# A two-layer transformer with adaptive layer norm: the residual x held on chip, norm and projection stages as plain three-stage sequences

### What does this kernel compute?

```python
def _layernorm(x, axis=-1, eps=1e-05):
    m = jnp.mean(x, axis=axis, keepdims=True)
    v = jnp.var(x, axis=axis, keepdims=True)
    return (x - m) / jnp.sqrt(v + eps)
...
    mod = (_silu(L1_c) @ L1_wmod).reshape(L1_c.shape[0], 6, 1, -1)
    sa, ca, ga, sb, cb, gb = (mod[:, 0], mod[:, 1], mod[:, 2], mod[:, 3], mod[:, 4], mod[:, 5])
    ga = (2 * (ga >= 0) - 1) * jnp.maximum(jnp.abs(ga), 0.25)
    gb = (2 * (gb >= 0) - 1) * jnp.maximum(jnp.abs(gb), 0.25)
    h = _layernorm(x, axis=-1) * (1 + ca) + sa
    x = x + ga * _L1_attn_ref(h, ...)     # 16 heads of 8; q and k divided by their L2 norm
    h = _layernorm(x, axis=-1) * (1 + cb) + sb
    x = x + gb * _L1_ffn_ref(h, ...)      # two layers: attention in windows of 64 (8 heads of 64), gated MLP
    return x
```

### Which lines change?

All of x is loaded once at the start into a tile that stays (`g.x`, 8 batches x 512 x 128), and every stage reads and writes it there; the loads of x in the projections, the attentions, the gate, the combine, the local input and the local layers, and the stores of x, are gone. Both projections, the gate and the local input (and the VectorE part of the combine) are plain sequences of steps in place of loops: step `it` works on the norm's first half of batch `it + 2`, its second half of `it + 1`, and the projection of `it`; in the projections the last split parts of `it - 1` come with it. For that h, the variance and the reciprocal deviation have two slots; the variance goes to bank 0, so that the mean of a batch waits for the epsilon of the one before. The repetition over columns goes: the spread takes the one column with a stride of zero as its weights. In projection 1 the copy of the spread norms goes from VectorE to ScalarE, and in the gate the copy of the turned tokens too.

In the diff below, removed lines of the old stage functions, which stand above, are mostly left out.

```diff
+    g.x = g.sb("x_all", [P, B, N])
...
                              (cT[:, :, :], ins["cT"]), (wmod[:, :, :], ins["wmod"])):
                 sp.dma_start(dst, src).then_inc(ld, 16)
+            for b in range(B):
+                sp.dma_start(g.x[:, b, :], ins["xT"][b]).then_inc(g.x_loaded[b], 16)
...
-def norm_load(g, sp, m, slot, x):
-    sp.dma_start(g.xn[:, slot, :], x).then_inc(g.ns[f"x_loaded{slot}"], 16)
-def norm_mean(g, pe, m, slot):
+def norm_mean(g, pe, m, b):
     s = g.ns
-    pe.wait_ge(s[f"x_loaded{slot}"], m * 8 + (16 - 8 * slot))
-    pe.wait_ge(s["xc"], m)
-    pe.matmul(g.bank[0][:, :], g.mean_w[:, :], g.xn[:, slot, :], start=True, stop=True).then_inc(s["mean"], 1)
-def norm_center(g, dve, m, slot):
+    pe.wait_ge(s["veps"], m)
+    pe.matmul(g.bank[0][:, :], g.mean_w[:, :], g.x[:, b, :], start=True, stop=True).then_inc(s["mean"], 1)
+def norm_center(g, dve, m, b):
     s = g.ns
     dve.wait_ge(s["mean"], m + 1)
-    if not isinstance(m, int) or m:
+    if m >= 2:
         dve.wait_ge(s["xh"], m - 1)
-    dve.tensor_tensor(g.xnc[:, slot, :], g.xn[:, slot, :], g.bank[0][:, :], ALU.subtract).then_inc(s["xc"], 1)
...
 def norm_variance(g, pe, m):
     s = g.ns
     pe.wait_ge(s["sq"], m + 1)
-    pe.wait_ge(s["xh"], m)
     for c in range(CH):
-        mm = pe.matmul(g.bank[1][:, c:c + 1], g.sq[:, c * P:(c + 1) * P], g.mean_w[:, 0:1],
+        mm = pe.matmul(g.bank[0][:, c:c + 1], g.sq[:, c * P:(c + 1) * P], g.mean_w[:, 0:1],
                        start=True, stop=True, skip_group_check=True)
     mm.then_inc(s["var"], 1)
...
 def norm_epsilon(g, dve, m):
     s = g.ns
     dve.wait_ge(s["var"], m + 1)
-    dve.wait_ge(s["rstd"], m)
-    dve.tensor_scalar(g.nvar[:, :], g.bank[1][:, 0:CH], LN_EPS, None, ALU.add).then_inc(s["veps"], 1)
+    if m >= 2:
+        dve.wait_ge(s["rstd"], m - 1)
+    dve.tensor_scalar(g.nvar[:, m % 2, :], g.bank[0][:, 0:CH], LN_EPS, None, ALU.add).then_inc(s["veps"], 1)
...
 def norm_power(g, pool, m):
     s = g.ns
     pool.wait_ge(s["veps"], m + 1)
+    if m >= 2:
+        pool.wait_ge(s["rstd_psum"], m - 1)
+    pool.tensor_tensor(g.nrstd[:, m % 2, :], g.nvar[:, m % 2, :], g.minus_half[:, 0:CH], ALU.pow)\
+        .then_inc(s["rstd"], 1)
 def norm_spread(g, pe, m):
     s = g.ns
+    pe.wait_ge(s["rstd"], m + 1)
+    pe.wait_ge(s["xh"], m)
     for c in range(CH):
+        mm = pe.matmul(g.bank[1][:, c * P:(c + 1) * P], g.nrstd[:, m % 2, c:c + 1].broadcast_to([P, P]),
+                       g.ident[:, :], start=True, stop=True, skip_group_check=True)
     mm.then_inc(s["rstd_psum"], 1)
+def norm_scale(g, dve, m):
     s = g.ns
     dve.wait_ge(s["rstd_psum"], m + 1)
     dve.wait_ge(s["h"], m)
+    dve.tensor_tensor(g.xh[:, :], g.xnc[:, m % 2, :], g.bank[1][:, :], ALU.mult).then_inc(s["xh"], 1)
+def norm_finish(g, dve, m, scale, shift, col):
+    s = g.ns
     dve.wait_ge(s["xh"], m + 1)
+    dve.tensor_scalar(g.h[:, m % 2, :], g.xh[:, :], g.mod[:, scale, col:col + 1], g.mod[:, shift, col:col + 1],
+                      ALU.mult, ALU.add).then_inc(s["h"], 1)
+def project(g, layer):
     nc, s = g.nc, g.ps
     lo, hi = B * layer, B * (layer + 1)
...
+            def mean(it):
                 if layer == 0:
+                    pe.wait_ge(g.x_loaded[it], 16)
+                norm_mean(g, pe, it + base, it - lo)
+            def project_turned(it, m):
+                if m == 0:
+                    pe.wait_ge(g.ns["h"], it + base + 1)
+                if it:
+                    pe.wait_ge(s["ra"] if m % 2 == 0 else s["rb"], it * 2 - 1 + m // 2)
+                pe.matmul(g.bank[2 + m][:, :], g.wq[:, 0, m, :], g.h[:, it % 2, :],
+                          start=True, stop=True).then_inc(s["qk_psum"], 1)
+            def project_qk(it):
+                pe.wait_ge(g.ns["h"], it + base + 1)
+                pe.wait_ge(s["rot"], it * 2 - 2)
+                for w in range(2):
+                    pe.matmul(qk_bank(it, w)[:, :], g.wq[:, 1, w, :], g.h[:, it % 2, :],
+                              start=True, stop=True).then_inc(s["qk_psum"], 2)
+            def project_v(it):
                 pe.wait_ge(s["v_kept"], it)
                 for c in range(CH):
+                    mm = pe.matmul(g.bank[6][:, c * C:(c + 1) * C], g.h[:, it % 2, c * P:(c + 1) * P],
                                    g.wq[:, layer, 4 if layer == 0 else 2, :], start=(c == 0), stop=True,
                                    skip_group_check=True)
                 mm.then_inc(s["v_psum"], 1)
+            def sum_squares(it):
+                pe.wait_ge(s["l2_sq"], (it - lo) * 2 + 2)
+                pe.wait_ge(s["l2_copied"], (it - lo) * 2)
+                for w in range(2):
+                    for c in range(CH):
+                        mm = pe.matmul(g.bank[7][:, CH * w + c:CH * w + c + 1], g.ra[:, w, c * P:(c + 1) * P],
+                                       g.ones_w[:, 0:1], start=True, stop=True, skip_group_check=True)
+                mm.then_inc(s["l2_sums"], 1)
+            def spread_norms(it, w):
+                if w == 0:
+                    pe.wait_ge(s["l2_inv"], it - lo + 1)
+                else:
+                    pe.wait_ge(s["l2_copied"], (it - lo) * 2 + 1)
+                for c in range(CH):
+                    at = CH * w + c
+                    mm = pe.matmul(g.bank[7][:, c * P:(c + 1) * P], g.l2inv[:, at:at + 1].broadcast_to([P, P]),
+                                   g.ident[:, :], start=True, stop=True, skip_group_check=True)
+                mm.then_inc(s["l2_psum"], 1)
+            for it in steps:
+                if layer == 0:
+                    if inside(it):
+                        project_turned(it, 0)
+                        project_turned(it, 1)
+                    if inside(it + 1):
+                        norm_spread(g, pe, it + 1 + base)
+                    if inside(it + 2):
+                        mean(it + 2)
+                    if inside(it):
+                        project_turned(it, 2)
+                        project_turned(it, 3)
+                    if inside(it + 2):
+                        norm_variance(g, pe, it + 2 + base)
+                    if inside(it):
+                        project_v(it)
+                else:
+                    if inside(it + 1):
+                        norm_spread(g, pe, it + 1 + base)
+                    if inside(it):
+                        sum_squares(it)
+                    if inside(it + 2):
+                        mean(it + 2)
+                    if inside(it):
+                        project_v(it)
+                        spread_norms(it, 0)
+                    if inside(it + 1):
+                        project_qk(it + 1)
+                    if inside(it + 2):
+                        norm_variance(g, pe, it + 2 + base)
+                    if inside(it):
+                        spread_norms(it, 1)
         @block.scalar
         def _(act):
+            def square_qk(it):
+                for w in range(2):
+                    act.wait_ge(s["qk_psum"], it * 4 + 2 * w + 2)
+                    act.wait_ge(s["l2_sums"], it - lo)
+                    act.activation(g.ra[:, w, :], qk_bank(it, w)[:, :], ACT.Square).then_inc(s["l2_sq"], 1)
+            def copy_norms(it, w):
+                act.wait_ge(s["l2_psum"], (it - lo) * 2 + w + 1)
+                act.wait_ge(s["rot"], it * 2 + w - 1)
+                act.activation(g.rb[:, w, :], g.bank[7][:, :], ACT.Copy).then_inc(s["l2_copied"], 1)
+            def first_part(it, w):
+                act.wait_ge(s["rot"], it * 2 + w + 1)
+                act.wait_ge(g.parts_stored[it % 2], it // 2 * 2 * PARTS * 16)
+                act.activation(g.parts[:, it % 2, w, 0, :], g.qk[:, 2 * (it % 2) + w, :], ACT.Copy)\
+                   .then_inc(s["part1"], 1)
+            def second_part(it, w):
+                act.wait_ge(s["res1"], it * 2 + w + 1)
+                act.activation(g.parts[:, it % 2, w, 1, :], g.res[:, w, :], ACT.Copy).then_inc(s["part2"], 1)
+            for it in steps:
+                if inside(it - 1):
+                    second_part(it - 1, 0)
+                    second_part(it - 1, 1)
                 if layer == 0:
+                    if inside(it):
+                        first_part(it, 0)
+                    if inside(it + 2):
+                        norm_square(g, act, it + 2 + base)
+                    if inside(it):
+                        first_part(it, 1)
+                else:
+                    if inside(it + 2):
+                        norm_square(g, act, it + 2 + base)
+                    if inside(it):
+                        copy_norms(it, 0)
+                    if inside(it + 1):
+                        square_qk(it + 1)
+                    if inside(it):
+                        copy_norms(it, 1)
+                        first_part(it, 0)
+                        first_part(it, 1)
...
         @block.gpsimd
         def _(pool):
             def power(it):
```

(233 more changed lines are left out.)

284 lines of the change are left out of this document (48 added, 236 removed).

### What did one profiled run look like?

How to read it: one execution, slowest core, us unless ns; L and a number is a source line. 1 busy time by engine, 2 the same in 40 slices (tenths; PEclk the granted TensorE clock), 3 DMA queues, 4 the chain that set the end, 5 groups by cost and what they waited for, 6 DMA issues and landing times. The chain is left out here.

```text
span 2390.1 us, 43220 instructions
## 1 busy us (share of the span) xinstructions
PE 1863.2 (78%) x12868; PEld 967.4 (40%) x12868; DVE 1444.4 (60%) x2490; ACT 1159.5 (49%) x2802; POOL 919.2 (38%) x1067
## 2 busy tenths in 40 slices
PE   3649998994528445539999998648999999999996
PEld 2324444432416334422222222324555555555552
DVE  2646777642401224337888885236888888888882
ACT  0216566550003111105777777006776777777672
POOL 2423444441140343220111110126666767666660
PEclk9868899875559766658999999559999999999996
DMA  1211222212023311111222222221111111111110
GB/s 58 86 59 64 77 86 91 72 63 89 16 64 99 97 56 49 39 66 57 89 92 89 81 85 69 73 89 31 40 37 34 43 35 38 40 53 36 38 50 20
DMA packets 95916, 146.47 MB, mean 61 GB/s; under 512 B 13776, under 2 KB 48595, under 8 KB 95568
## 3 DMA queue, kind: packets, MB, share of 16 engines
q1 hardware_dynamic: 93776, 141.17, 18.5%
q0 software_dynamic: 2048, 4.16, 0.6%
HBM read 80.57 MB, written 49.28 MB: 54 GB/s over the span
## 5 line engine op out<-in xcount | busy, mean ns | idle before, releaser
L932 DVE TENSOR_REDUCE M_sb<-banks 128x1 f32<-128x512 f32 (+3 forms) x1024 | 538.8, 581 | 199.5 <-PE banks L732 114.7
L818 ACT ACTIVATE probs_sb<-banks 128x512 f32<-128x512 f32 (+3 forms) x1024 | 474.5, 520 | 240.9 <-PE banks L758 236.7
L729 PE MATMUL banks<-K_sb,Q_sb 72*128 72x512 bf16 (+3 forms) x1024 | 371.2, 368 | 82.3 <-DMA K_sb<-qk_dram 49.6
L758 PE MATMUL banks<-Q_sb,K_sb 75*128 75x512 bf16 (+3 forms) x1024 | 357.5, 356 | 3.2 <-ACT probs_sb L818 2.9
L773 PE MATMUL banks<-probs_sb,V_sb 128*32 128x512 f32 (+3 forms) x2048 | 248.7, 556 | 8.6 <-issue 4.8
L729 PEld LDWEIGHTS banks<-K_sb,Q_sb 72*128 72x128 bf16 x1024 | 103.0, 101 | 357.9 <-DVE M_sb L932 213.0
L1795 ACT ACTIVATE l_p_sb<-banks,l_nb_sb,l_inv_sb 128x128 f32<-128x128 f32 x512 | 228.0, 465 | 12.4 <-DVE l_nb_sb L1967 12.2
L1873 POOL TENSOR_TENSOR l_inv_sb<-l_clip_sb,l_minus_half_sb 128x16 f32<-128x16 f32 x64 | 186.2, 2910 | 58.7 <-DVE l_clip_sb L1942 56.9
L1881 POOL TENSOR_TENSOR l_pn_sb<-l_p_sb,l_rs_sb 128x512 f32<-128x512 f32 x128 | 150.0, 1172 | 147.0 <-DVE l_rs_sb L1973 145.5
L243 ACT ACTIVATE sq_sb<-xc_norm_sb 128x512 f32<-128x512 f32 x32 | 20.1, 629 | 321.4 <-DVE xc_norm_sb L236 321.4
L1866 POOL TENSOR_TENSOR l_ts_sb<-l_t_sb 128x1024 f32<-128x1024 f32 x64 | 153.3, 2396 | 42.1 <-DVE l_t_sb L1921 24.9
(11 more groups left out here) (206 smaller groups left out, 3592.2 us busy)
## 6 DMA issues: line engine op xcount, KB each, us to landing
Q_sb<-qk_dram SPq DMA_DIRECT2D x192, 96.0 KB
o_dram<-osum_sb SPq DMA_DIRECT2D x64, 256.0 KB, 4.0
l_vs_sb<-l_vt_sb SPq DMA_DIRECT2D x112, 128.0 KB, 2.3
qk_dram<-parts_sb SPq DMA_DIRECT2D x96, 128.0 KB
K_sb<-qk_dram SPq DMA_DIRECT2D x32, 288.0 KB
x_norm_sb<-x SPq DMA_DIRECT2D x24, 256.0 KB, 2.7
spack_sb<-o_dram SPq DMA_DIRECT2D x16, 256.0 KB, 3.6
opack_sb<-o_dram SPq DMA_DIRECT2D x16, 256.0 KB, 3.7
```

The lines of the kernel that those rows point to most:

```text
L729: mm = pe.matmul(out[:, 0:width], g.Q[0:RK, slot, h, k * P:(k + 1) * P], g.K[0:RK, slot, hk(h), 0:width], start=True, stop=not causal)
L758: pe.matmul(SB[ring % 3][:, t0:N], g.K[0:RM, q, hk(h), k * P:(k + 1) * P], g.Q[0:RM, q, h, t0:N], start=True, stop=True).then_inc(s["b_sco ...
L818: act.activation(g.probs[:, k, h, t0:N], SB[ring % 3][:, t0:N], ACT.Exp, scale=scale)\
L932: dve.reduce_max(g.M[:, u % 2, k, h:h + 1], SA[ring % 3][:, 0:width], AX.X, negate=True)\
```

### How fast was the old version?

| | us |
|---|---|
| median of 3 runs | 2399.97 |
| lowest, highest | 2394.66, 2402.62 |
| the profiled execution | 2391.83 |
| its span in the trace | 2390.1 |
| TensorE (PE) busy | 1863.2, 78% of the span |
| VectorE (DVE) busy | 1444.4, 60% |
| ScalarE (ACT) busy | 1159.5, 49% |
| GpSimd (POOL) busy | 919.2, 38% |

### Faster or slower?

The kernel now needs 4.4% less time.

The changed kernel takes 2291.79 us (median of 4 runs, 2290.2 to 2298.75); the kernel before, run beside it, 2397.4 us (4 runs). The ratio is 0.9563, with a 95% interval of 0.9535 to 0.9591: 105.6 us less. The profiled execution of the changed kernel is 2298.75 us, the slowest of the four; its span is 2297.2 us.

What follows compares the result with a forecast made beforehand. A batch of the projections was bounded by stores, TensorE and, in the second, a GpSimd loop. Savings of 67, 16, about 4, 10, 8 and 7 us, together 112, gave 2288 us, range 2255 to 2325.

Steps and rivals of the forecast that it cites:

- The second projection: Second projection stage: fill 12, eight batches of 12, tail and store drain 14, so 122 us for 189, 67 saved.
- this wait of about 7 us: Second projection: TensorE waits about 7 of 23.5 us a batch for x, loaded behind six stores; the wait goes.
- The terms inside that stage: Second projection, per batch: stores 8.9 us, TensorE about 10.3, VectorE under 7.5, GpSimd loop about 11; 12 taken.
- a loop through GpSimd: Second projection: a loop through the power and remainder of GpSimd stays, about 11 us a batch.
- the filling, the last batches and the drain of the stores: Second projection, outside its eight batches: fill 12 us, tail and store drain 14 us.
- The first projection: First projection stage: 9.8 us a batch (12.8 before), 12 + 78 + 14 = 104 us for 120; 16 saved, about 4 more from x already there.
- the floor, the stores: Projections: the stores of a batch, 786 KB at about 88 GB/s, take 8.9 us.
- The gate and the local input: Gate: 6.7 us a batch to about 5.6, and the load ahead, 10 saved; local input: 6.6 to about 5.4, 8 saved.
- the busy time of TensorE: Local input: TensorE is busy 46 of 63 us at the clock 0.50, before the change.
- The combine and the ends of the attentions: Stores of x that end the two attentions and the combine go, 2.4 us each, 7 us saved together.

### Why was the prediction right in its total, and where its steps missed?

The measured time, 2291.8 us, is 3.8 us above the forecast of 2288 and inside its range of 2255 to 2325. That nearness is partly luck. The forecast took 112 us off; the medians differ by 105.6, the two traces only by 93, and within them the stages miss in both directions: both projections gained 7 us more than forecast, the gate and the local input 23 us less.

The main cause of the 105.6 us is the time of a batch in the second projection, which fell from 23.4 to 10.05 us in the middle of the stage. Part of it is that the mean no longer waits for a load of x behind the stores (16.1 us a batch with that alone), the rest that the norm of a batch, started two steps ahead, runs beside the projection of another. The stage went from 188.8 to 118.5 us; the first projection gave 23.7 us more.

**The second projection.** The prediction held that a load of x waits behind the stores of the batch before, that this wait of about 7 us goes with the loads, and that the stage then takes 122 us. It took 118.5, and with x on chip alone the batch did lose 7.3 us. But the removal of the loads was only one of two causes that overlap. With x on chip and nothing else changed, the stage took 151.0 us: 38 us gained. With the whole change and one load of the same size per batch put back into the queue of the stores, it took 121.7 us: 67 us gained. So the rest of the change nearly gives the gain of this stage by itself: it starts the norm of a batch two steps ahead, and a load that is issued 13 us ahead of its mean, and that took at most 8.1 us to land, holds nothing up in the middle of the stage. Holding x on chip hides the same wait in another way; behind the sequence it is worth 3 us here, or 8 by the shortest of the three traces without the loads (113.5 us). For the whole kernel x on chip alone gave 65.5 us and the full change with the loads put back into the projections 93.8 us (this one has x on chip in all other stages), both on a second chip where the kernel before takes 2382.2 us. The two gains do not add up.

What "the rest of the change" holds was not taken apart. With x on chip alone, 1.45 us pass between the end of the power and the first spread of the norms of q and k, for a copy on VectorE; in the changed kernel 0.05 us. So by the rows about 1.4 of the 6 us between 16.1 and 10.05 are that copy and not the sequence, an estimate. TensorE also ran at a granted clock of 1.00 in the batches of 10.05 us, for 0.71 in those of 16.1, and was busy 9.4 us for 13.0.

**The terms inside that stage** were off in two directions. The prediction took 12 us a batch, above a loop through GpSimd that it put at 11; the trace has 10.05 at full clock, and it is this loop. One turn of it, in the timeline of the changed kernel:

```profile
874.92 1.88 POOL L436 TENSOR_TENSOR l_inv_sb<-l_sb,minus_half_sb 128x8 f32<-128x8 f32 x1
...
876.85 1.16 PE L348 MATMUL banks<-ident_sb,l_inv_sb 128*128 128x128 f32 x8 [0.36 <-POOL l_inv_sb L436]
...
877.85 1.88 PE L321 MATMUL banks<-h_sb,wq_sb 128*128 128x512 f32 x4
...
879.57 0.95 PE L230 MATMUL banks<-mean_w_sb,sq_sb 128*128 128x1 f32 x8
...
880.38 1.14 PE L348 MATMUL banks<-ident_sb,l_inv_sb 128*128 128x128 f32 x8
...
881.55 0.60 ACT L396 ACTIVATE rb_sb<-banks 128x512 f32<-128x512 f32 x1 [1.19 <-PE banks L348]
...
882.04 0.62 ACT L401 ACTIVATE parts_sb<-qk_sb 128x512 bf16<-128x512 f32 x1
...
882.74 2.27 POOL L441 TENSOR_TENSOR res_sb<-qk_sb,parts_sb 128x512 f32<-128x512 f32 x2 [0.94 <-ACT parts_sb L401]
...
884.98 1.88 POOL L436 TENSOR_TENSOR l_inv_sb<-l_sb,minus_half_sb 128x8 f32<-128x8 f32 x1
```

From power to power 10.06 us pass with no gap over 0.1 us: power, first spread, q and k of the next batch, a variance, second spread, copy, bf16 part of q, the two remainders, power. The first steps of the stage were slower, up to 11.9 us at a granted clock of 0.71, so that the average is 10.5. Eight batches of 10.5 are 84 us; the other 34.5 us are the filling, the last batches and the drain of the stores, for which the prediction had 26. The two errors, 12 us too long and 8.5 us too short, mostly cancelled.

**The first projection** was forecast at 104 us and took 96.6. Its seven steps from mean to mean took 7.3 to 11.2 us, 8.4 on average, for the 9.8 of the prediction. The list of waits between 60 and 115 us of the changed kernel (engine, line, what it waited for; us, times, longest) shows what the prediction had named as the floor, the stores, beside a longer wait of ScalarE for VectorE:

```profile
ACT parts_sb L401 <- DVE qk_sb L483: 20.2, 9, 3.2
...
ACT parts_sb L401 <- DMA qk_dram<-parts_sb: 12.7, 4, 3.9
```

ScalarE waits 12.7 us for earlier stores of the parts to land. The stores moved 92 GB/s in one batch of this stage, not the 88 of one microsecond of the drain before; 786 KB at that rate take 8.5 us, and the steps took 8.4. With one load of 256 KB for each batch put back into the same queue the stage took 103.4 us, 6.8 more, of which 2.5 lie ahead of its first mean. This fits the stores as the limit; no run isolates it from TensorE, which the prediction put at 8.1 us a batch.

**The gate and the local input are the step that failed.** The prediction gave them 18 us, from 6.7 and 6.6 us a batch to 5.6 and 5.4. They lost 1.9 and 3.1 us, although each had also lost a load of x ahead of its first mean, and the local input a store of x. With x on chip alone, in the loops of before, the local input took 58.7 us on the second chip (and the gate 71.6), so there the sequence itself costs 9 us. The steps of the local input took 7.2 to 8.6 us after the change; one of 7.5 us:

```profile
1448.01 1.05 PE L230 MATMUL banks<-mean_w_sb,sq_sb 128*128 128x1 f32 x8 [1.44 <-ACT sq_sb L223]
1449.10 0.16 DVE L240 TENSOR_SCALAR n_var_sb<-banks 128x4 f32<-128x4 f32 x1 [1.35 <-PE banks L230]
1449.34 1.01 POOL L248 TENSOR_TENSOR n_rstd_sb<-n_var_sb,minus_half_sb 128x4 f32<-128x4 f32 x1 [6.61 <-DVE n_var_sb L240]
...
1450.40 1.97 PE L257 MATMUL banks<-ident_sb,n_rstd_sb 128*128 128x128 f32 x8 [1.34 <-POOL n_rstd_sb L248]
...
1452.16 1.92 PE L208 MATMUL banks<-x_all_sb,mean_w_sb 128*128 128x512 f32 x2
...
1454.12 0.69 DVE L216 TENSOR_TENSOR xc_norm_sb<-x_all_sb,banks 128x512 f32<-128x512 f32 x1 [1.02 <-PE banks L208]
...
1454.84 0.63 ACT L223 ACTIVATE sq_sb<-xc_norm_sb 128x512 f32<-128x512 f32 x1 [6.88 <-DVE xc_norm_sb L216]
...
1455.52 1.05 PE L230 MATMUL banks<-mean_w_sb,sq_sb 128*128 128x1 f32 x8 [1.44 <-ACT sq_sb L223]
```

Every row starts within 0.1 us of the end of the one above, or before it: with three batches in work, the chain of a batch still runs end to end, and beside it only the scale and shift on VectorE. The new program order puts the spread, which waits for the variance, the epsilon and the power just made, ahead of the next mean, which needs none of them beyond the epsilon; TensorE stands 1.34 us for the power, and the mean behind it stands too. The Trainium skill says the same of the engine in "PSUM — Partial Sum Buffer", section "Engine vs sequencer instructions": matmuls start and complete in program order; this trace agrees, with the mean that begins at 1452.16 behind the spread of 1450.40. The kernel before had the mean first, and a batch took 6.6 us:

```profile
1525.30 2.05 PE L228 MATMUL banks<-x_norm_sb,mean_w_sb 128*128 128x512 f32 x2
...
1527.24 2.08 PE L282 MATMUL banks<-ident_sb,n_spread_sb 128*128 128x128 f32 x8
...
1531.88 2.06 PE L228 MATMUL banks<-x_norm_sb,mean_w_sb 128*128 128x512 f32 x2
```

With the mean put before the spread, and the difference before the scale on VectorE, the gate went to 45.3 us and the local input to 46.2, and the kernel to 2239.1 us, 143 us under the kernel before on the second chip (a ratio of 0.9379, for 0.9563 of the full change). A bank of its own for the variance, so that the mean need not wait for the epsilon, left both stages at 67.6 and 68.0 us in one run: the order was the cause, not the shared bank. For these stages the prediction named only the busy time of TensorE (46 of 63 us) and did not follow the order of one engine through a step.

**The combine and the ends of the attentions** were to give 7 us, from stores of x of 2.4 us each. The combine gave 1.5. The attentions' own times differ by +10.3 and -6.6 us between the two profiled executions, and the first took 372 to 376 us in the four variants that were run on the second chip, none of which changes its order; a store of 2.4 us can't be read out of that.

What stays open: of the 105.6 us between the medians, 90.5 lie in the stages whose order the change touches, 12.5 come from the profiled executions, which lie 5.6 us under and 7.0 us over their medians, and 2.4 are left over from the attentions and everything else. Which stages hold the 12.5 us is not known; the attentions, whose granted clock moves from run to run (0.83 and 0.86 in the first attention of the two traces, 0.91 and 0.92 on the second chip), are large enough, but no run isolates them.

### What carries over to other kernels?

When a wait can be hidden by starting earlier or removed by keeping the data on chip, price each alone: here starting earlier, with the copies that went along, gave 67 us and keeping the data on chip 38 of the same 70. In a plain sequence of steps write down, for each engine, which instruction stands behind one that waits for the chain's own last link: two pairs of calls in the wrong order made a norm of three batches in work run end to end, and cost 45 us in two stages. A count of busy time per step is a floor only; the time of a step is the longest loop through the engines, and it can be added up from the rows (10.05 us at full clock here, link by link).

### What did the runs show of the hardware?

The spread takes one column with a stride of zero as its weights in place of a copied square tile, and the loading of the weights costs the same: in the local input the eight loads take 1.78 us in the slow rows of both traces (the kernel before first, then the changed one), so the copy on VectorE, 0.43 us in the chain of each norm, saved nothing in the load.

```profile
1527.23 1.78 PEld L282 LDWEIGHTS banks<-ident_sb,n_spread_sb 128*128 128x128 f32 x8 [1.46 <-DVE n_spread_sb L274]
...
1457.91 1.78 PEld L257 LDWEIGHTS banks<-ident_sb,n_rstd_sb 128*128 128x128 f32 x8 [1.42 <-POOL n_rstd_sb L248]
```

Stores of parts from 128 partitions in rows of 1 KB moved 88 to 93 GB/s with the 16 DMA engines busy to only 27 or 28%. With the mean ahead of the spread the gate had fewer gaps on TensorE (41.6 of 45.3 us busy, for 56.4 of 68.9) and a granted clock of 0.80 for 0.62, and this change of order gained twice what was expected of it; x on chip alone made the gate longer, 71.6 us for 67.0, at 0.55 for 0.63. Why the clock fell there no run tells.
